# Light rotations of an edge list handled in the list's own rows instead of in gathered groups of 508

### What does this kernel compute?

```python
def step(mat, t):                       # mat: 256 x 256, 106,250 edges in order
    i, j, theta = t                     # i = src, j = dst, theta = edge_weight
    c, s = jnp.cos(theta), jnp.sin(theta)
    ri, rj = mat[i], mat[j]             # reads are clamped to row 255
    mat = mat.at[i].set(c * ri - s * rj)   # writes out of range are dropped
    mat = mat.at[j].set(s * ri + c * rj)
    return (mat, None)
m = lax.scan(step, eye(256), (src, dst, edge_weight))[0].T
x = x + layernorm(x) @ m                # x: 6250 x 256
x = x + slice_attention_ffn(layernorm(x))   # 8 heads of 64 slices, INNER = 512, W_out: 512 x 256
```

### What does the change do?

The number of terms that go in groups stops at the last pair; the last group that has one is an unrolled copy of the heavy loop's body without the preparation of a next group. A light term is fetched by its column in its own partition: one indirect DMA for a column of 125 terms, 48 columns in three parts of 16, with the shift taken from the partition's own memory, so that only the term itself is fetched. Within a part, equal targets in a partition are joined by comparing all pairs of its 16 columns; TensorE adds up the columns with one-hot rows times diagonals into sums over 125 partitions, the parts are joined, and scans over the 125 partitions give the result. Columns beyond 48 (at least one is always run) go through a loop, one column a turn. Three tasks of the heavy loop move from GpSimd to VectorE. The search for pairs and the count of groups move from the edges phase to the rotations phase, behind the first gathers, and the loads of the counts move to just before the loops.

```diff
...
 
...
-            pe.matmul(counts_ps[:, 0:ROWS + 1], total_bc[:, :], follows[0:ROWS, :], start=True,
-                      stop=True).then_inc(offsets_ready, 1)
+            pe.matmul(counts_ps[:, 0:ROWS + 1], total_bc[:, :], follows[0:ROWS, :], start=True, stop=True)
+            pe.matmul(own_ps, before[0:ROWS, 0:ROWS], total_bc[:, 0:1], start=True, stop=True).then_inc(offsets_ready, 1)
...
+        def late_columns(engine):
+            engine.wait_ge(lates_ready, 1)
+            return engine.value_load(lates_i[0:1, 0:1], min_val=1, max_val=TERMS - COLUMNS)
...
+            def gather_light():
+
+                pool.wait_ge(light_index_ready, 1)
                 pool.sem_inc(gathers_begun, 1)
+                for k in range(COLUMNS):
+                    pool.indirect_dma_start(
+                        out=light_raw[:, k, :], out_offset=None, in_=term_table[:, :],
+                        in_offset=bass.IndirectOffsetOnAxis(ap=light_i[:, k:k + 1], axis=0)
+                    ).then_inc(light_gathered[k // PART], 16)
...
             gather_terms(1)
             gather_d(2)
+            gather_light()
+            n = groups(pool)
             with pool.Fori(0, n) as i:
-
-                pool.wait_ge(held_ready, i + 1)
-                vectors_others()
                 gather_terms(i + 2)
-
-                pool.wait_ge(entries_ready, i + 1)
-                pool.tensor_tensor(lower_next[:, :, :], lower_next[:, :, :], lower_other[:, :, :],
-                                   ALU.add).then_inc(entries_added, 1)
-                pool.wait_ge(entries_added, i + 1)
-
-                pool.wait_ge(gathered, i * UP + UP)
-                pool.tensor_tensor(lower[:, :, :], lower_next[:, :, :], lower_mask[:, :, :],
-                                   ALU.mult).then_inc(lower_ready, 1)
                 gather_d(i + 3)
+            late = late_columns(pool)
+            with pool.Fori(0, late) as e:
+                pool.wait_ge(late_index_ready, e + 1)
                 pool.sem_inc(gathers_begun, 1)
+                pool.indirect_dma_start(
+                    out=late_raw[:, :], out_offset=None, in_=term_table[:, :],
+                    in_offset=bass.IndirectOffsetOnAxis(ap=late_i[:, 0:1], axis=0)).then_inc(late_gathered, 16)
...
+            def list_light():
+
+                link(dve.tensor_scalar(row_base[:, :], pcol[:, :], float(TERMS), None, ALU.mult))
+                link(dve.scalar_tensor_tensor(light_f[:, :], shifts[:, 0:COLUMNS], row_base[0:ROWS, 0:1],
+                                              iota_row[0:ROWS, 0:COLUMNS], ALU.add, ALU.add))
+                dve.tensor_scalar(light_i[:, :], light_f[:, :], float(TABLE - 1), None,
+                                  ALU.min).then_inc(light_index_ready, 1)
...
+            def light_decode(c, part):
+
+
+                at = slice(part * PART, part * PART + PART)
+                raw_of = light_raw[:, at, :]
+                change, give_of = weight[:, part, 0, :], weight[:, part, 1, :]
+                dve.tensor_scalar(here_light[:, :], iota_row[0:ROWS, at], light_count[:, 0:1], None, ALU.is_lt)
+                dve.wait_ge(light_gathered[part], 16 * PART)
+                c.mark(dve.tensor_scalar(flag[:, :], raw_of[:, :, 0], float(D), None, ALU.is_ge))
+                c.settle()
+                c.mark(dve.scalar_tensor_tensor(target[:, at], flag[:, :], float(-D), raw_of[:, :, 0],
+                                                ALU.mult, ALU.add))
+                dve.tensor_tensor(change, raw_of[:, :, 2], here_light[:, :], ALU.mult)
+                c.mark(dve.tensor_tensor(give_of, raw_of[:, :, 3], here_light[:, :], ALU.mult))
+                c.settle()
+                c.link(dve.scalar_tensor_tensor(spill[:, :], target[:, at], float(LAST), give_of,
+                                                ALU.is_equal, ALU.mult))
+                dve.tensor_tensor(give_of, give_of, spill[:, :], ALU.subtract)
+                c.link(dve.tensor_tensor(change, change, spill[:, :], ALU.add))
+
+            def light_weights(c, part):
+
+
+                at = slice(part * PART, part * PART + PART)
+                change, give_of = weight[:, part, 0, :], weight[:, part, 1, :]
+                dve.tensor_tensor(same[:, :, :], target[:, at].unsqueeze(2).to_broadcast([ROWS, PART, PART]),
+                                  target[:, at].unsqueeze(1).to_broadcast([ROWS, PART, PART]), ALU.is_equal)
+                c.link(dve.scalar_tensor_tensor(spill[:, :], target[:, at], float(LAST), change,
+                                                ALU.is_equal, ALU.mult))
+                dve.tensor_tensor(same[:, :, :], same[:, :, :], after_mask[:, :, :], ALU.mult)
+                c.link(dve.tensor_scalar(spill[:, :], spill[:, :], 1.0, None, ALU.add))
+                c.mark(dve.tensor_tensor_scan(kept_255[:, part * PART + 1:part * PART + PART + 1], spill[:, :],
+                                              nothing[0:ROWS, :].to_broadcast([ROWS, PART]),
+                                              kept_255[:, part * PART:part * PART + 1], ALU.mult, ALU.add))
+                c.settle()
+                c.mark(dve.tensor_tensor(factor[:, :, 1:PART + 1], same[:, :, :],
+                                         change.unsqueeze(1).to_broadcast([ROWS, PART, PART]), ALU.mult))
+                c.settle()
+                c.mark(dve.tensor_scalar(factor[:, :, 1:PART + 1], factor[:, :, 1:PART + 1], 1.0, None, ALU.add))
+                dve.tensor_tensor(give_of, give_of, kept_255[:, at], ALU.mult)
+                c.settle()
+                c.link(dve.tensor_tensor_scan(product[:, :, :].rearrange("p k j -> p (k j)"),
+                                              factor[:, :, :].rearrange("p k j -> p (k j)"),
+                                              restart[:, :, :].rearrange("p k j -> p (k j)"), 0.0,
+                                              ALU.mult, ALU.add))
+                dve.tensor_tensor(weight[:, part, :, :], weight[:, part, :, :],
+                                  product[:, :, PART].unsqueeze(1).to_broadcast([ROWS, 2, PART]),
+                                  ALU.mult).then_inc(weights_ready, 1)
+
+            def mark_light(part, columns):
+                for j in columns:
+                    if part > 0:
+                        dve.wait_ge(added, (part - 1) * PART + (j + 1))
+                    dve.tensor_scalar(hot[:, j, :], iota_row[0:ROWS, :],
+                                      target[:, part * PART + j:part * PART + j + 1], None,
+                                      ALU.is_equal).then_inc(marked, 1)
+
+            def join(c, part):
+
+
+                dve.wait_ge(added, part * PART + PART)
+                if part == 0:
+                    dve.tensor_scalar(keep_f[:, :, :], part_ps[0][:, :, 0, :], 1.0, None, ALU.add)
+                    c.link(dve.tensor_copy(give[:, :, :], part_ps[0][:, :, 1, :]))
+                else:
+                    dve.scalar_tensor_tensor(grown[:, :, :], part_ps[part][:, :, 0, :], 1.0, give[:, :, :],
+                                             ALU.add, ALU.mult)
+                    c.link(dve.scalar_tensor_tensor(keep_f[:, :, :], part_ps[part][:, :, 0, :], 1.0, keep_f[:, :, :],
+                                                    ALU.add, ALU.mult))
+                    c.link(dve.tensor_tensor(give[:, :, :], grown[:, :, :], part_ps[part][:, :, 1, :], ALU.add))
+
+            def late_column(c, e):
+
+                column = e + COLUMNS
+                c.link(dve.tensor_tensor(late_f[:, :], shifts[:, bass.ds(column, 1)], late_base[:, :], ALU.add))
+                dve.tensor_scalar(late_i[:, :], late_f[:, :], float(TABLE - 1), None,
+                                  ALU.min).then_inc(late_index_ready, 1)
+                c.link(dve.tensor_tensor(late_here[:, :], late_k[:, :], light_count[:, :], ALU.is_lt))
+                dve.tensor_scalar(late_k[:, :], late_k[:, :], 1.0, None, ALU.add)
+                dve.tensor_scalar(late_base[:, :], late_base[:, :], 1.0, None, ALU.add)
+                dve.wait_ge(late_gathered, e * 16 + 16)
+                c.link(dve.tensor_scalar(late_flag[:, :], late_raw[:, 0:1], float(D), None, ALU.is_ge))
+                c.link(dve.scalar_tensor_tensor(late_target[:, :], late_flag[:, :], float(-D), late_raw[:, 0:1],
+                                                ALU.mult, ALU.add))
+                c.link(dve.tensor_scalar(late_weight[:, :], late_raw[:, 2:4], late_here[:, 0:1], None, ALU.mult))
+                c.link(dve.scalar_tensor_tensor(late_spill[:, :], late_target[:, :], float(LAST), late_weight[:, 1:2],
+                                                ALU.is_equal, ALU.mult))
+                dve.tensor_tensor(late_weight[:, 0:1], late_weight[:, 0:1], late_spill[:, :], ALU.add)
+                c.link(dve.tensor_tensor(late_weight[:, 1:2], late_weight[:, 1:2], late_spill[:, :], ALU.subtract))
```

(220 more changed lines are left out.)

422 lines of the change are left out of this document (170 added, 252 removed).

### What did one profiled run look like?

How to read it: one execution, slowest core, us unless ns; L and a number is a source line. 1 busy time by engine, 2 the same in 40 slices (tenths; PEclk the granted TensorE clock), 3 DMA queues, 4 the chain that set the end, 5 groups by cost and what they waited for, 6 DMA issues and landing times. The chain is left out here.

```text
span 632.1 us, 9192 instructions
## 1 busy us (share of the span) xinstructions
PE 494.1 (78%) x2079; PEld 343.1 (54%) x2079; DVE 428.1 (68%) x1123; ACT 257.1 (41%) x835; POOL 256.2 (41%) x277
## 2 busy tenths in 40 slices
PE   0823601188776777679999999999999997899997
PEld 0412400166665776445565655656556555788886
DVE  6999994677867656567878787787887756122222
ACT  0301600156552333144555545555455554333332
POOL 2000004588566630025555454554545550892000
PEclk9975955589976678688999999999999999899999
DMA  9953310000000000000000000000000000122222
GB/s 265 259 94 107 109 37 17 1 3 0 1 2 1 2 1 1 1 0 1 1 0 0 0 0 0 0 0 0 0 0 0 2 1 2 37 75 74 73 74 71
DMA packets 12281, 20.76 MB, mean 33 GB/s; under 512 B 3980, under 2 KB 10870, under 8 KB 12010
## 3 DMA queue, kind: packets, MB, share of 16 engines
q1 hardware_dynamic: 9428, 20.42, 11.8%
q0 software_dynamic: 2304, 0.10, 0.5%
q10 hardware_dynamic: 528, 0.00, 0.0%
HBM read 9.87 MB, written 10.65 MB: 32 GB/s over the span
## 5 line engine op out<-in xcount | busy, mean ns | idle before, releaser
L1742 PE MATMUL logit_ps<-wxs,normed_t 128*125 128x512 f32 x200 | 91.8, 602 | 3.1 <-ACT normed_t L1701 3.1
L1758 PE MATMUL zt_ps<-weights,normed 125*128 125x512 f32 x200 | 90.0, 593 | 0.0
L1975 PE MATMUL sum_ps<-q_sb,here 128*125 128x256 f32 x400 | 88.3, 384 | 1.7 <-ACT here L1955 1.7
L1975 PEld LDWEIGHTS sum_ps<-q_sb,here 128*125 128x125 f32 x400 | 76.2, 191 | 13.8 <-ACT here L1955 2.1
L1553 POOL TENSOR_TENSOR deviation<-deviation,minus_half 125x4 f32 (+1 forms) x26 | 26.3, 1010 | 114.2 <-DVE deviation L1612 114.2
L1557 POOL TENSOR_TENSOR logits<-logits,top 125x512 f32<-125x512 f32 x50 | 52.2, 1044 | 43.4 <-DVE top L1629 43.4
L1989 DVE TENSOR_TENSOR done<-sum_ps,x_sb 125x256 f32<-125x256 f32 x50 | 21.2, 424 | 70.2 <-DMA out_x<-done 53.2
L1742 PEld LDWEIGHTS logit_ps<-wxs,normed_t 128*125 128x125 f32 x200 | 37.9, 190 | 52.1 <-issue 51.2
L1758 PEld LDWEIGHTS zt_ps<-weights,normed 125*128 125x128 f32 x200 | 36.0, 190 | 35.9 <-issue 35.9
L1684 ACT ACTIVATE logits<-logits 125x512 f32<-125x512 f32 x50 | 31.5, 630 | 57.7 <-POOL logits L1557 57.7
L1720 PE MATMUL rotated_ps<-mat_t,x_t 128*125 128x256 f32 x200 | 51.0, 401 | 3.5 <-DVE deviation L1612 3.5
(11 more groups left out here) (293 smaller groups left out, 936.9 us busy)
## 6 DMA issues: line engine op xcount, KB each, us to landing
out_x<-done SPq DMA_DIRECT2D x50, 125.0 KB
x_sb<-in_x SPq DMA_DIRECT2D x1, 5600.0 KB
term_table<-wt_sb SPq DMA_DIRECT2D x1, 2975.0 KB
d_table<-wt_sb SPq DMA_DIRECT2D x1, 743.8 KB
x_sb<-in_x SPq DMA_DIRECT2D x1, 650.0 KB
raw<-term_table,term_i POOLq DMA_INDIRECT x36, 2.3
wt_sb<-in_L_ffn_W_x SPq DMA_DIRECT2D x1, 512.0 KB
wfx_sb<-in_L_ffn_W_fx SPq DMA_DIRECT2D x1, 512.0 KB
```

The source lines that it names most:

```text
L1742: last = pe.matmul(logit_ps[j][:, :], normed2_t[:, j, k * TP:(k + 1) * TP], wxs[:, k, :], start=(k == 0), stop=(k == K2 - 1))
L1758: last = pe.matmul(zt_ps[k][:, :], normed2[:, m % SLOTS, j, k * P:(k + 1) * P], weights[:, j, :], start=False, stop=True, skip_group_check ...
L1975: last = pe.matmul(sum_ps[j][:, :], here[:, j, k, :], q_sb[:, k, :], start=(k == 0), stop=(k == PAIRS - 1))
```

### How fast was the old version?

| what | value |
|---|---|
| median of three runs | 632.49 us (631.80 to 632.67) |
| the profiled execution | 633.9 us, span 632.1 us |
| busy share of the span: PE, DVE, ACT, POOL | 78%, 68%, 41%, 41% |
| mean granted TensorE clock, of full speed | 0.889 |
| edges phase ends, mat_t copied (in the span) | 96.69 us, 260.94 us |

### What happened to the run time?

Run time went down by 3.6%.

The changed kernel took 610.36 us (median of four runs, 606.75 to 625.07); its time is 0.964 of the time before, with a 95% interval of 0.9593 to 0.9687. One run, the one at 625.07, fell into a slower state that some executions show, and it and three like it further down (616.17, 626.47 and 627.18 us) are in no ratio. The profiled execution has a span of 609.1 us against 632.1, so 23.0 us less.

The account below looks back on a forecast made before the run. The prediction took the copying of mat_t as what counts: columns ending near 215 us plus an end of about 10 put it near 227, 34 us earlier. 632.5 - 34 gives 599; it predicted 600 us, range 588 to 614.

Parts of the forecast that it names:

- mat_t at 227 us: Copy of mat_t, which the next phase's first product reads: near 227 us instead of 260.9, 34 us earlier.
- The main cause of the gain: Light part of the rotations phase: the seven old light turns begin on VectorE at 170.4 and take 90.5 us.
- the last part's terms at 190 us: Light fetches on GpSimd: eight ahead end at 127.5, 48 columns take 59 us, to 187; terms there near 190.
- near 165 us: Heavy groups: they keep their form, nothing is allowed for moved tasks, and the heavy part ends near 165.
- the forecast 5: Start of the rotations phase: 1.97 us of VectorE idling, two memsets and count arithmetic go; about 5 us earlier.
- The three tasks that came to VectorE: Heavy groups: three tasks come to VectorE, a next group's preparation goes; nothing allowed for them.
- The column price: Light columns: two products (0.48 each) and two diagonals (0.39 each), about 0.9 us a column with both engines overlapping.
- The late loop: Columns beyond 48: a turn is about 10 us, mostly covered for the first; one turn, perhaps two or three.
- The end from there to mat_t: End of the light part: joins, four scans of 125, mixing and transposes take about 10 us.
- everything behind mat_t only shifts: From mat_t's copy to the kernel's end: everything should simply shift, so 632.5 - 34 gives 599 us.

Follow-up runs that it names:

- three like it further down: Slow-state runs of two variants of the changed kernel: light fetches of 128 rows (616.17 us); first part's decode moved from third to fifth heavy level (626.47, 627.18 us).
- the other three kernels with the change: Changed kernel with light work and fetches behind the heavy groups (639.12 us), with only that work (609.48), or with first part's decode two levels later (606.40, 607.77).

### Why was the prediction right, and where its steps missed?

The prediction was 600 us (588 to 614) by way of mat_t at 227 us; the kernel took 610.4, with mat_t at 236.4.

**The main cause of the gain held.** Before, a light turn fetched a shift, then the term, 128 ranks at a time: eight indirect DMAs and their round trip, 12.8 us a turn, with VectorE, TensorE and ScalarE waiting in between. GpSimd's rows of one turn of the kernel before show it, four fetches of terms (L773), four of shifts (L744), and a wait until VectorE has the next addresses from them:

```profile
187.62 0.95 POOL L773 DMA_INDIRECT raw<-term_table,term_i  x1 [2.73 <-DVE term_i L873]
...
196.75 0.95 POOL L744 DMA_INDIRECT gathered_d<-d_table,index_i  x1 [0.31 <-issue]
200.45 0.94 POOL L773 DMA_INDIRECT raw<-term_table,term_i  x1 [2.76 <-DVE term_i L873]
```

After, the 48 light fetches need nothing but the list, so GpSimd begins them at 129.9 us and does 40 of their 73 us under the heavy groups. Made to begin 30.3 us later, with everything else alike, the kernel took 639.1 us instead of 609.5, which is more than before the change (631.7). What the fetch of the term alone, without the shift's, would be worth in the old order was not tried. The rival, that fewer and shorter scans bring the gain, does not hold for the whole: with scans cut to an eighth in the old kernel, the turns that fetch stayed at 12.6 to 12.7 us, and only the last turns and the end gave something, 11 us of mat_t in all and 6.1 us of the time. There TensorE was the busy engine (9.04 of the 10 us from 230 to 240, at a granted clock of 0.67).

**A fetch of 125 rows was priced as one of 128.** The prediction put the last part's terms at 190 us, from 1.23 us for a fetch, 59 us for the 48. That was read from fetches of 128 rows (and a little short even for them: the 9.8 us hold eight fetches but only seven of the gaps between them); a fetch of the list's 125 rows takes 1.20 us and a gap of 0.30, so 1.50, and the 48 took 73 us. The terms were there at 205.8, and 2 of these 16 us come from the later start (129.9 instead of 127.5). This is the term that was mis-sized, and with it the forecast had the wrong chain ending last: it had the terms lie ready some 10 us before TensorE came to them, so that the columns set the end, but TensorE was done with the second part at 208.3 and waited 2.6 us. It carried most of the miss in mat_t: with 128 rows a fetch (0.944 us and the same gap) TensorE's columns did set the end, and mat_t came at 228.8 us, within 2 us of the forecast. It does not account for the miss in the time, as that kernel took 606.1 to 616.2 us.

The traces show how the rows were cut: the data of each fetch of 125 rows went in 5 packets of 400 bytes, that of each fetch of 128 rows in 16 packets of 128 bytes. By the Trainium skill's page "DMA: Bandwidth & Descriptors", in the section on why a DMA increments its semaphore by 16, a DMA is split over the largest number of engines, up to 16, that divides the slowest dimension of its access patterns; worked out from that, an estimate, it is 5 for 125 rows and 16 for 128. The packets agree with it, but no run here shows that this split is what makes the fetch dearer for GpSimd.

**The heavy groups got longer.** They were to end near 165 us. The phase did start earlier, the first index coming at 98.98 instead of 102.28, so 3.3 us and not the forecast 5. The forecast had VectorE's idle time at the start of the phase (1.97 us) and the counting go; VectorE was through with the edges phase 3.4 us earlier, at 93.3, but then idled 3.85 us. SyncE waits 3.6 us in both kernels for the write of the shift table that is issued at 92.2, and that the phase cannot begin before it has landed fits this, but was not tried. The three tasks that came to VectorE cost nothing, as forecast: from its first masked level on the first heavy group took 19.6 us instead of 19.8. But the last heavy group now holds the first part's decode, a 3.04 us wait for its terms and its weights, for which the forecast had nothing, and its last level came at 170.1, 2.0 us later than before the change. As long as the last part's terms came late this cost nothing: with this work behind the heavy groups mat_t stayed at 236.5. With 128 rows a fetch, where TensorE never waits, 3.3 of the 7.6 us won came from an earlier end of the heavy groups.

**The column price came out, in part by luck, and TensorE's gap added to it.** The forecast was 0.9 us a column; the second part took 13.67 us for 16, so 0.85. But the forecast took 0.48 us, the mean of one record of a product, for the price of a product. A product of this type leaves two records that overlap (64 records for the 32 products of a part): the row that the forecast read, 48 records of products with the heavy matrix in 16.7 us, is 24 products, 0.70 us each, over stretches with granted clocks from 0.50 to 1.00. At 1.00 a product of a column took 0.43 us, and so near 0.48.

The third part took 15.2 us, after TensorE had waited 2.6 us for it: the granted clock was 0.50, the lower of its two levels (1.2 GHz), from 211 to 213 us, and 1.00 (2.4 GHz) from 214 on. With no wait, in the kernel with 128 rows a fetch, it took 13.67 us at 1.00 throughout. After a wait of 6.1 us, in the kernel with the light work behind the heavy groups, it took 16.7 us, with 0.50 from 209.5 to 215.5. By the page "TensorE: Matmul & The Clock Gate" of the Trainium skill (Part 1, the clock gate) the lower level of 1.2 GHz is the idle one, and activity brings back 2.4 GHz. The three traces agree with it.

**The late loop was right.** It was forecast at one turn, mostly covered. It made one, its fetch (218.1 to 220.7 us) was done while TensorE was on the last part, and its product came straight behind that part. The end from there to mat_t took 10.2 us, as forecast.

**That everything behind mat_t only shifts missed by 1.5 us in the profiled execution.** The first store came 282.7 us behind mat_t (283.2 before), but the 50 stores took 90.0 us instead of 88.0. They can take more: in the kernel with 128 rows a fetch they took 93.8, and half of what its earlier mat_t had won was lost there. In the other three kernels with the change they took 87.6 to 88.1 us, so they do not come with the change as such. Why the stores are slower in some executions is open; it was not tried.

### What carries over to other kernels?

A fetch that depends on another fetch sets a period that no faster arithmetic shortens: look whether the address can be had from memory that is already on the chip, and issue the fetches under work that doesn't need them. Price a transfer from a row of the same shape, since three rows fewer made this one dearer by a quarter of a microsecond, 48 times. And where two chains meet, as the fetches and TensorE's columns do here, look which one waits: ending the heavy groups 6.6 us earlier only made TensorE wait longer for its terms and moved mat_t by 0.1 us, while cheaper fetches moved it by 7.6.

### What was not expected of the hardware?

- An indirect DMA of 125 rows of 16 bytes keeps GpSimd for 1.20 us and lands 2.6 us after its issue (median); one of 128 rows takes 0.94 us and 2.3 to 2.4 us. The data of the first goes in 5 packets, that of the second in 16.
- The same 50 stores of 125 KB took 87.6 to 88.4 us in five traces and 90.0 and 93.8 in two, in kernels whose output phase is the same program.
- A longer wait made the same TensorE work longer: the last part's 16 columns took 13.67, 15.2, 15.4 and 16.7 us after waits of 0, 2.6, 3.3 and 6.1 us.
